# High and low part of a transposed tile: one operation each over two PSUM banks, in place of two halves

## The edit

The high part of a transposed tile is made by one ScalarE operation over 768 columns that lie in two PSUM banks (384 in each), where it was two operations of 384 columns. The low part is made by one VectorE operation in the same way. The semaphores `hi` and `lo` count one for each tile where they counted two, so VectorE's operation waits for the whole high part. What is computed is the same.

```diff
-        def turned(b, half):
-            return ps_t[b][:, half, 0:HC].rearrange("p (k n) -> p k n", n=P)
+        def turned(b):
+            return ps_t[b][:, :, 0:HC]
+
+        def halves(t):
+            return t[:, :, :].rearrange("p (h k) n -> p h (k n)", h=2)
...
-                eng.wait_ge(s["lo"], 2 * (q - NTILE) + 2)
+                eng.wait_ge(s["lo"], q - NTILE + 1)
...
                 act.wait_ge(s["turned"], it.no["turn"] + 1)
-                for h in range(2):
-                    nc.scalar.activation(t_hi[q % 2][:, 3 * h:3 * h + 3, :], turned(it.buf["turn"], h),
-                                         ACT.Relu if it.kind == "A" else ACT.Copy).then_inc(s["hi"], 1)
+                nc.scalar.activation(halves(t_hi[q % 2]), turned(it.buf["turn"]), ACT.Relu if it.kind == "A" else ACT.Copy).then_inc(s["hi"], 1)
...
-                for h in range(2):
-                    dve.wait_ge(s["hi"], 2 * (q - NTILE) + 1 + h)
-                    o, x, y = t_lo[q % 2][:, 3 * h:3 * h + 3, :], turned(it.buf["turn"], h), t_hi[q % 2][:, 3 * h:3 * h + 3, :].bitcast(F32)
-                    if it.kind == "A":
-                        nc.vector.scalar_tensor_tensor(out=o, in0=x, scalar=0.0, in1=y, op0=ALU.max, op1=ALU.subtract).then_inc(s["lo"], 1)
-                    else:
-                        nc.vector.tensor_tensor(o, x, y, ALU.subtract).then_inc(s["lo"], 1)
+                dve.wait_ge(s["hi"], q - NTILE + 1)
+                o, x, y = halves(t_lo[q % 2]), turned(it.buf["turn"]), halves(t_hi[q % 2]).bitcast(F32)
+                if it.kind == "A":
+                    nc.vector.scalar_tensor_tensor(out=o, in0=x, scalar=0.0, in1=y, op0=ALU.max, op1=ALU.subtract).then_inc(s["lo"], 1)
+                else:
+                    nc.vector.tensor_tensor(o, x, y, ALU.subtract).then_inc(s["lo"], 1)
```

## The program it belongs to

```
def _L0_gnn_ref(x, edge_index, W1, ...):            # 1 head, edges and self loops
    h = _gat_layer(x, W1, att_src1, att_dst1, b1, src, dst, n_nodes)
    h = jax.nn.relu(h)
    out = _gat_layer(h, W2, att_src2, att_dst2, b2, src, dst, n_nodes)
    return out
# _gat_layer: h = x @ W; softmax over each node's incoming edges of
# leaky_relu(h[src] @ a_src + h[dst] @ a_dst); out = sum of alpha * h[src], plus b
...
def _L1_gnn_ref(x, edge_index, W1, ...):            # on the first 625 nodes as targets, 8 heads, then 1
    h = gat_layer(x, W1, a_src1, a_dst1, b1, src, dst, heads=8, out_c=96, concat=True)
    h = jax.nn.elu(h)
    out = gat_layer(h, W2, a_src2, a_dst2, b2, src, dst, heads=1, out_c=768, concat=False)
    return out
...
x = _layernorm(x + _L0_gnn_ref(x, edge_index, ...))
x = _layernorm(x + _L1_gnn_ref(x, edge_index, ...))
```

## Where the time went without the edit

| | |
|---|---|
| median of 3 runs | 2301.5 us (2299.07 to 2304.39) |
| the profiled execution's own time | 2301.05 us |
| span of the profile | 2299.4 us |
| TensorE, matmul busy | 1781.9 us (77%) |
| VectorE busy | 1524.8 us (66%) |
| ScalarE busy | 741.5 us (32%) |
| GpSimd busy | 865.1 us (38%) |

### Profiler output for the unedited kernel

One profiled execution on the slowest core, in us unless ns is written; L12 is line 12 of the kernel. 1 busy time (PEld: TensorE's weight loads), 2 busy tenths in 40 slices (PEclk: granted clock), 3 DMA queues, 4 the chain that ended last, 5 costly groups with the idle time before them and its releaser, 6 DMA issues.

```text
span 2299.4 us, 29762 instructions
## 1 busy us (share of the span) xinstructions
PE 1781.9 (77%) x10226; PEld 1756.7 (76%) x10226; DVE 1524.8 (66%) x3493; ACT 741.5 (32%) x1920; POOL 865.1 (38%) x845
## 2 busy tenths in 40 slices
PE   5789999999889999999988985995424989860000
PEld 5789999999889999999988985995423989860000
DVE  5654433332479977743477877777758889976996
ACT  1001111111112111111256653555534333334664
POOL 0017776740343434400033352232424332116774
PEclk9899999999999999999999997998666989955555
DMA  4338743443677766742467786877787555439995
GB/s 146 90 92 152 141 125 126 125 129 100 213 222 246 232 210 213 227 140 81 124 216 267 252 299 211 282 267 253 234 283 253 167 173 158 127 93 315 346 359 213
DMA packets 135751, 454.02 MB, mean 197 GB/s; under 512 B 26340, under 2 KB 26357, under 8 KB 135592
## 3 DMA queue, kind: packets, MB, share of 16 engines
q0 software_dynamic: 54944, 231.30, 32.9%
q1 hardware_dynamic: 79640, 217.99, 28.8%
q10 hardware_dynamic: 1008, 2.75, 0.3%
HBM read 299.06 MB, written 152.90 MB: 197 GB/s over the span
## 4 chain that ended last, share of the span: by engine, by line
PE 54%; DVE 26%; DMA 6%; ACT 5%; issue 4%; POOL 3%; SPq 1%; DVEq 0%; POOLq 0%
PE psum L820 50%; DVE acc L1024 6%; DMA ring<-h,pairs 4%; PE psum L797 3%; DVE acc L1022 3%; DVE st L1031 2%; POOL ring L563 2%; DVE t_lo L889 2%; DVE st L1032 2%; DVE ring L1006 1%; ACT xone L737 1%; DVE one_b L1117 1%; DVE mv L1034 1%; DMA out<-wide,perm_out 1%; ACT t_hi L650 1%
## 5 line engine op out<-in xcount | busy, mean ns | idle before, releaser
L820 PE MATMUL psum<-w_hi,t_hi 128*128 128x384 f32 (+3 forms) x2988 | 1048.1, 351 | 122.2 <-DVE t_lo L889 88.9
L820 PE MATMUL psum<-w_lo,t_hi 128*128 128x384 f32 (+3 forms) x2988 | 1029.6, 345 | 0.0
L820 PE MATMUL psum<-w_hi,t_lo 128*128 128x384 f32 (+3 forms) x2988 | 1026.2, 343 | 0.0
L820 PEld LDWEIGHTS psum<-w_hi,t_hi 128*128 128x128 f32 x2988 | 587.1, 196 | 130.6 <-DVE t_lo L889 94.4
L820 PEld LDWEIGHTS psum<-w_lo,t_hi 128*128 128x128 f32 x2988 | 587.7, 197 | 0.0
L820 PEld LDWEIGHTS psum<-w_hi,t_lo 128*128 128x128 f32 x2988 | 587.3, 197 | 0.0
L906 DVE TENSOR_TENSOR hrow<-psum,bias 128x384 f32<-128x384 f32 x382 | 211.0, 556 | 460.3 <-PE psum L820 459.5
L650 ACT ACTIVATE t_hi<-psum 128x384 fp32r<-128x384 f32 x356 | 154.7, 488 | 493.8 <-PE psum L820 469.4
L563 POOL DMA_INDIRECT ring<-h,idx_q x169 | 190.4, 1127 | 227.5 <-DVE acc L1010 113.6
L582 POOL DMA_INDIRECT xrow<-in_xp,perm x79 | 75.4, 954 | 488.3 <-DVE acc L1024 236.8
L1024 DVE SCALAR_TENSOR_TENSOR acc<-ring,al,acc 128x768 f32<-128x768 f32 x219 | 223.4, 1020 | 7.7
(11 more groups left out here) (178 smaller groups left out, 1745.0 us busy)
## 6 DMA issues: line engine op xcount, KB each, us to landing
h<-hrow SPq DMA_DIRECT2D x208, 385.0 KB, 5.0
ring<-h SPq DMA_DIRECT2D x79, 385.0 KB, 6.6
xrow<-in_xt SPq DMA_DIRECT2D x76, 384.0 KB, 3.9
x<-xone SPq DMA_DIRECT2D x51, 384.0 KB, 6.3
xrow<-x SPq DMA_DIRECT2D x51, 384.0 KB, 6.3
h<-hrow SPq DMA_DIRECT2D x50, 388.0 KB, 4.9
raw<-in_L_gnn_W SPq DMA_DIRECT2D x18, 384.0 KB, 6.7
ring<-h,pairs POOLq DMA_INDIRECT x180, 6.5
```

The costliest lines, as they stand in the source:

```text
L820: ins = nc.tensor.matmul(ps_h[q % 2][:, half, c0:c1], a_[q % 2][:, k, :], b_[i][:, k, half * HC + c0:half * HC + c1], start=start, stop=stop)
```

## Expected

It took TensorE to bound the first stage and VectorE's waits for the high part to matter in 1140 to 1700 us. Terms: 10 + 3 - 3 - 2 = +8 us, giving 2309.5 us, range 2299 to 2319.

## Timing with the edit

Run time went up by 0.67%.

The changed kernel takes 2315.94 us (median of 4 runs, 2315.65 to 2319.12) against 2300.56 us (4 runs of before, 2299.07 to 2304.39): ratio 1.0067, 95% interval 1.005 to 1.0085, that is +15.4 us. The profiled execution of the changed kernel has a span of 2317.3 us, 17.9 us more than that of before.

What follows compares the result with a forecast made beforehand.

Steps and rivals of the forecast that it cites:

- the step named for it: 1140 to 1700 us: low part waits for the whole high part, 0.42 us longer, net 0.36 us where VectorE waits.
- The term for B: 1140 to 1700 us: +10 us for 28 waits from 1400 us, +3 us for a third of 28 before.
- The items A: First stage from about 580 us: TensorE busy nine tenths of the time, both parts have slack, nothing should move.
- The two terms that failed: -3 us for VectorE's 0.06 us savings on some 50 third-stage tiles; -2 us for later transfers hiding some loss.
- The strongest way to the other side: VectorE's waits mostly slack regained before TensorE needs the tile; 11 us saved over 178 tiles counts for half, 2296 us.

## Afterwards

### Why the prediction was right, and where its sum was off

**The main cause.** The change costs 15.4 us (ratio 1.0067, 95% interval 1.005 to 1.0085), because VectorE's low part must now wait for the whole high part, in a stage where VectorE and ScalarE hand work to and fro. With the halves kept and only this longer wait put in, the kernel lost 19.0 us; with the wait in items B alone 17.4 us. With ScalarE's high part moved ahead of the small operations that wait for VectorE's moments (and ahead of one copy of a product), so that it was ready in time, one operation over two banks and two halves came out 0.6 us apart, within the scatter, both about 30 us below the kernel before. So what costs is the wait; the operations over two banks cost nothing there that stands out of the scatter.

**Direction, and the step named for it: right.** The prediction said that two halves already run back to back, so that merging saves little, and that the later start costs more where VectorE waits. The traces show 1.02 us for both low halves and 0.955 us for the one operation, and VectorE's wait for the high part in B up from 64.8 us (56 times) to 81.9 us (58 times). It said 0.42 us later, 0.36 us net; the timeline shows 0.32 us later and 0.26 us net, partly since the one ScalarE operation (0.81 us) is itself shorter than the pair (0.87 us). With the halves kept and only the longer wait put in, the same step starts 0.38 us later, so 0.42 us was a little too much from the start. Another step agrees: at the 30th tile of B VectorE stood idle 1.26 us before the low part with halves there, and 1.58 us in the changed kernel.

**The term for B: right in size, by two errors that cancel.** The prediction had +13 us: 28 waits behind 1400 us at the full 0.36 us, +10 us, and a third of that price for the 28 before, +3 us, because TensorE was thought nearer to its limit there. Measured was +14.5 us between the changed kernel and one with halves in B alone. The price was too high, and the division was wrong: in the profiles of these two kernels the changed one had lost 6.6 us at the 30th of B's 58 tiles, near 1400 us, and 14.3 us at the end of B. At 0.26 us net the 56 waits come to 14.6 us, so nearly all of them count in full, in the first half of the stage as in the second. That the total fell so near is luck.

**The items A: right, or nearly.** The prediction said that nothing moves there. In A VectorE's waits for the high part rose from 11.9 to 32.8 us, and the stage grew from 563.5 to 565.3 us. VectorE waits for TensorE's products there, 162.0 us before and 148.8 us after: most of the new wait is taken out of an old one. Three of the four profiles with the change in A have 565.0 to 565.3 us for the stage and the fourth 563.5 us; the four with halves there have 562.5 to 563.8 us. So A may cost 1 to 2 us; that isn't settled.

**The two terms that failed.** The prediction took off 3 us for VectorE's shorter operations in C and 2 us for transfers that would hide some of the loss. Neither was there. With the change made everywhere but in B the kernel did not gain, it lost 3.4 us (ratio 1.0012, 1.0003 to 1.0021), and B's loss came through whole. So the sum came to +8 us and not to +15 or more. In C the prediction counted only the saving, with 50 tiles where there are about 40, and not the later start: 41 tiles behind B save 0.06 us each, 2.5 us, but VectorE's wait for the high part behind B rose from 1.7 us (3 times) to 8.3 us (17 times). The stage didn't change by either: behind B seven of eight profiles, with halves or without, lie between 623.6 and 625.2 us, and that of the changed kernel alone at 628.4 us, which a second profile of the same kernel (625.2 us) doesn't repeat. Where the 3.4 us arise isn't settled, A apart: profiles of kernels alike up to the start of A reach it anywhere from 581.3 to 585.2 us.

**The strongest way to the other side** was that VectorE's waits are slack that it regains before TensorE needs the tile. That fell: with the change in B too, against the change outside B alone, TensorE's own wait for the low part rose by 14.6 us in B, beside 14.3 us of stage length, and taking VectorE's wait away gained 29.6 us. (In the profiles of the two kernels compared at first TensorE's wait rose by 6.2 us of 10.5.)

The Trainium skill, "Perfetto Trace Analysis", section "Optimizing Scalar/DVE Operations", says both halves of this: grouping into larger operations can improve throughput if the engine is saturated, and where ScalarE or VectorE aren't saturated but cause bubbles on other engines, "breaking up instructions may allow work to be completed sooner". This case agrees with the second: VectorE was busy 400 of 528 us in B and TensorE waited for it 79.5 us, and the split version was faster.

### What to carry to other kernels

Cutting a producer's operation in two lets the consumer start early; merging the two saves little (0.06 us here, since back-to-back halves of 0.55 us already overlap and take 1.02 us together) and gives up the early start (0.32 us). Look which of the two is on the path: if the consumer's idle time in front of the operation is ended by the producer, and the stage has no other wait that takes up the delay, leave it split. In A the first held for 61 of 79 tiles and the second didn't, and the stage lost 2 us at most. And if that wait repeats for every tile, look at what stands ahead of the producer in its own program: moving the high part forward, past two small operations and past the copy of half a product, gained 29.6 us, twice what the split is worth in B, and made the question of the split moot.

### What was not expected

The size of that reordering: VectorE's wait in B fell from 64.8 to 7.4 us, and the stage went from 528.2 to 493.6 us. The rest of the wait came back as others: VectorE's wait for the gathered rows (`lg` for `ring`, filled by transfers of pairs) rose from 27.3 to 39.7 us, and its idle time before `lg` that the profile puts down to no releaser from 1.0 to 14.3 us. That the transfers are the next limit of that stage is likely, and no run tried it.

Reading two PSUM banks in one operation had no price that the traces show: 0.81 us on ScalarE for 768 columns against 0.84 us from SBUF (another operation of the same size), and 0.955 us on VectorE against 0.956 us.
